# A fused recurrent and ternary FFN layer on eight cores: when the down weights of each block are loaded, signed and summed

**Profiler page.** One profiled execution on the slowest core, in us unless ns is written; L12 is line 12 of the kernel. 1 busy time (PEld: TensorE's weight loads), 2 busy tenths in 40 slices (PEclk: granted clock), 3 DMA queues, 4 the chain that ended last, 5 costly groups with the idle time before them and its releaser, 6 DMA issues.

```text
span 1724.7 us, 25595 instructions; the slowest of 8 cores (1714.4 to 1724.7 us)
## 1 busy us (share of the span) xinstructions
PE 1666.8 (97%) x8144; PEld 769.3 (45%) x8144; DVE 876.3 (51%) x1253; ACT 820.2 (48%) x1018; POOL 755.1 (44%) x492
## 2 busy tenths in 40 slices
PE   5999999999999989999999999999999999999998
PEld 2444444444444434444444444444444444444443
DVE  2444344335875376356337535733753663374367
ACT  1433333332446625654563564466366446635633
POOL 2000000000006976776584677658467656833610
PEclk9999999999999989999999999999999999999999
DMA  9866666651458935764673664556266456626704
GB/s 304 255 176 195 193 185 181 182 162 50 105 141 215 255 104 151 220 180 107 199 220 99 172 218 160 145 190 221 80 199 211 140 146 209 208 78 203 219 27 171
DMA packets 80194, 296.42 MB, mean 172 GB/s; under 512 B 9152, under 2 KB 9280, under 8 KB 79168
## 3 DMA queue, kind: packets, MB, share of 16 engines
q1 hardware_dynamic: 77760, 285.35, 55.9%
q0 software_dynamic: 2304, 9.44, 1.7%
HBM read 286.37 MB, written 8.39 MB: 171 GB/s over the span
## 4 chain that ended last, share of the span: by engine, by line
PE 81%; DMA 5%; issue 5%; DVE 5%; POOL 2%; ACT 1%; DVEq 0%; ACTq 0%; POOLq 0%; SPq 0%
PE PS L609 38%; PE PS L696 17%; PE PS L509 6%; PE PS L511 6%; PE PS L689 3%; PE PS L515 3%; PE PS L517 3%; PE PS L554 3%; DMA STG<-fd 2%; DMA XS<-xt 2%; PE PS L507 2%; DMA STG<-fu 1%; DVE AM L945 1%; DVE X L921 1%; DVE SP L1006 1%
## 5 line engine op out<-in xcount | busy, mean ns | idle before, releaser
L1029 DVE SCALAR_TENSOR_TENSOR X<-PS,RSD,X 128x512 f32<-128x512 f32 x336 | 241.8, 748 | 123.6 <-PE PS L696 117.5
L1211 ACT ACTIVATE A<-STG 128x1024 fp8e4<-128x1024 f32 x252 | 265.6, 1056 | 64.8 <-PE PS L609 48.6
L609 PE MATMUL PS<-XQ,S 128*128 128x512 f16 x992 | 236.0, 381 | 22.2 <-DVE PS L1107 19.0
L609 PE MATMUL PS<-XQ,A 128*128 128x512 f16 x976 | 230.8, 379 | 0.0
L609 PE MATMUL PS<-BT,A 128*128 128x512 f16 x976 | 229.2, 379 | 0.2 <-ACT PS L1288 0.2
L436 POOL TENSOR_TENSOR S<-AQ,AQ 128x1024 fp8e4<-128x1024 fp8e4 x1 | 3.8, 3762 | 506.7 <-ACT AQ L1211 506.7
L436 POOL TENSOR_TENSOR S<-A,A 128x1024 fp8e4<-128x1024 fp8e4 x61 | 122.4, 2006 | 213.1 <-ACT A L1211 213.1
L511 PE MATMUL PS<-XB,WT 128*128 128x512 bf16 x512 | 196.0, 383 | 0.0
L509 PE MATMUL PS<-XB,WT 128*128 128x512 bf16 x512 | 196.0, 383 | 0.0
L696 PE MATMUL PS<-WD,P 128*128 128x512 fp8e4 x672 | 165.3, 380 | 0.0
L609 PEld LDWEIGHTS PS<-XQ,S 128*128 128x128 fp8e4 x992 | 96.5, 98 | 143.0 <-issue 29.5
(11 more groups left out here) (118 smaller groups left out, 2245.7 us busy)
## 6 DMA issues: line engine op xcount, KB each, us to landing
STG<-fg SPq DMA_DIRECT2D x128, 512.0 KB, 5.0
STG<-fu SPq DMA_DIRECT2D x128, 512.0 KB, 5.2
STG<-fd SPq DMA_DIRECT2D x128, 512.0 KB, 5.7
STG<-wo SPq DMA_DIRECT2D x32, 512.0 KB, 8.2
STG<-wf SPq DMA_DIRECT2D x30, 512.0 KB, 7.1
STG<-wi SPq DMA_DIRECT2D x30, 512.0 KB, 6.3
STG<-wg SPq DMA_DIRECT2D x30, 512.0 KB, 8.4
XS<-xt POOLq DMA_DIRECT2D x16, 576.0 KB, 23.9
```

Of the source, the lines that this page charges most:

```text
L609: mm = tensor.matmul(bank(into), tile(weights, c), moving[:, :, c, :], start=(first and c == 0), stop=(c == 7), skip_group_check=True)
L1029: return vector.scalar_tensor_tensor(x2_part(t, o), bank(from_bank), RSD[:, t:t + 1], x2_part(t, o), ALU.mult, ALU.add)
L1211: scalar.activation(dst, STG[load % SLOTS][:], AF.Sign, saturate=False).then_inc(s_free, 1)
```

**Timings so far.**

| what | value |
|---|---|
| time, median of 3 runs | 1726.42 us (1725.03 to 1726.73) |
| the profiled execution: its own time, its span | 1726.26 us, 1724.7 us |
| spans of the eight cores | 1714.4 to 1724.7 us |
| mean granted TensorE clock of the cores | 0.993 to 0.996 |
| TensorE (PE) busy | 1666.8 us (97%) |
| VectorE (DVE), ScalarE (ACT), GpSimd (POOL) busy | 876.3, 820.2, 755.1 us |
| PE busy in 480 to 520, 520 to 560, 560 to 600, 600 to 640 us | 40.00, 38.91, 37.88, 32.40 us |
| granted clock in the same stretches | 1.00, 1.00, 1.00, 0.87 |
| DMA share in the same stretches | 0.49, 0.88, 0.91, 0.40 |

**Reference program.**

```python
# x: (8192, 2048)
i, f, g = x @ Wi.T, x @ Wf.T, x @ Wg.T
a = exp(log_sigmoid(f));  b = silu(i) * (1 - a)
h = linear_scan(a, b)                    # along the tokens
xg = h * silu(g)
y = xg * rsqrt(mean(xg**2) + 1e-5) * w_norm
x = layernorm(x + y @ Wo.T)

xq = round_to_int8_and_back(rms_norm(x)) # per row
p = silu(xq @ sign(W_g).T) * (xq @ sign(W_u).T)
x = layernorm(x + p @ sign(W_d).T)       # hidden size 8192
```

**Change tried.** Seven of the eight down tiles of the first block are loaded and signed in both halves during the Wo product, two halves for each of the first seven row tiles, behind the residual halves and gate or up signs of that row tile; the buffers are rearranged so that these tiles have room. The eighth follows in the first two sets. For the later blocks, five (before: eight) of the eight early halves are loaded and signed in the down product before, the other three in the first three sets of the block. GpSimd's down sums are placed behind other sets.

```diff
+DOWN_ORDER = (0, 4, 1, 5, 2, 6, 3, 7)
+EARLY = [(j, h) for h in range(2) for j in DOWN_ORDER[:7]]
+
+def down_of_row(t):
+    return EARLY[2 * t:2 * t + 2]
+
 FIRST_SETS = {3: (-2, 0), 4: (-1, 0), 5: (-2, 2), 6: (-1, 2)}
 for _t in range(NT):
     for _h in range(2):
         plan(L_X, (_t, _h), "x")
     if _t in FIRST_SETS:
         _i, _part = FIRST_SETS[_t]
         plan(L_A, (_i, _part), "s")
         plan(L_A, (_i, _part + 1), "s")
+    for _key in down_of_row(_t):
+        plan(L_WD, _key, "s")
 for _part in range(4):
     plan(L_A, (0, _part), "s")
-for _j in DOWN_ORDER[:4]:
-    plan(L_WD, (_j, 0), "s")
...
 def down_of_set(i):
     b, s = (i + 2) // NB, (i + 2) % NB
-    if b:
-        return [(NB * b + DOWN_ORDER[s], 1)]
-    if i < 2:
-        return [(DOWN_ORDER[4 + 2 * i + k], 0) for k in range(2)]
-    return [(DOWN_ORDER[2 * i - 4 + k], 1) for k in range(2)]
+    if b == 0:
+        return [(7, i)] if i < 2 else []
+    late = [(NB * b + DOWN_ORDER[s], 1)]
+    return late + [(NB * b + DOWN_ORDER[5 + s], 0)] if s < 3 else late
...
-            for _j in DOWN_ORDER:
+            for _j in DOWN_ORDER[:5]:
                 plan(L_WD, (_i + 3 + _j, 0), "s")
...
-        WD = at("WD", [128, NB * D], F8, r3 + 40960)
+        WD = [at(f"WD{j}", [128, D], F8, r5 + 2048 * j if j < 7 else r3 + 40960)
+              for j in range(NB)]
...
# SyncE: the same order as the plan above
                     signs(i, part)
                     signs(i, part + 1)
+                for j, h in down_of_row(t):
+                    down(j, h)
...
# GpSimd
-            for i in range(3):
-                sums(i)
-            for j in range(4):
-                down_sums(0, j, 0)
-                sums(3 + j)
-            down_sums(0, 0, 1)
-            gpsimd.wait_ge(v_ps4, 4)
-            for j in range(1, 4):
-                down_sums(0, j, 1)
-            for i in range(7, NW):
+            for i in range(NW):
                 sums(i)
                 b, s = i // NB, i % NB
+                if 1 <= i <= 4:
+                    down_sums(0, i - 1, 0)
+                if i == 5:
+                    down_sums(0, 0, 1)
+                if i == 6:
+                    gpsimd.wait_ge(v_ps4, 4)
+                    for j in range(1, 4):
+                        down_sums(0, j, 1)
                 if s == 7 and b + 1 < LAST:
-                    for j in range(4):
-                        down_sums(b + 1, j, 0)
-                if 1 <= b < LAST and s in (2, 4, 5):
-                    down_sums(b, (2, 4, 5).index(s), 1)
-                if 1 <= b < LAST and s == 6:
+                    down_sums(b + 1, 0, 0)
+                    down_sums(b + 1, 1, 0)
+                if b == 0 or b == LAST:
+                    continue
+                if s in (0, 2):
+                    down_sums(b, 2 + s // 2, 0)
+                if s in (3, 4):
+                    down_sums(b, s - 3, 1)
+                if s == 6:
                     gpsimd.wait_ge(v_ps4, 4 * b + 4)
+                    down_sums(b, 2, 1)
                     down_sums(b, 3, 1)
...
# ScalarE, row tile t of the Wo product
                     part(i, n)
                     part(i, n + 1)
+                for j, h in down_of_row(t):
+                    wd(j, h)
                 if 1 <= t < NT - 1:
                     rows_out(t - 1)
...
# ScalarE, in the down product
-                        if n in (5, 6):
-                            wd(i + 3 + DOWN_ORDER[3 * n - 13], 0)
...
-                            for j in DOWN_ORDER[3 * n - 12:3 * n - 10]:
+                            for j in DOWN_ORDER[2 * n - 8:min(2 * n - 6, 5)]:
                                 wd(i + 3 + j, 0)
```

More of the change, by code:

```diff
@@ L68 @@
         plan(L_A, (_i, _part + 1), "s")
+    for _key in down_of_row(_t):
+        plan(L_WD, _key, "s")
 for _part in range(4):
     plan(L_A, (0, _part), "s")
-DOWN_ORDER = (0, 4, 1, 5, 2, 6, 3, 7)
-for _j in DOWN_ORDER[:4]:
-    plan(L_WD, (_j, 0), "s")
 for _part in range(4):
@@ L99 @@
             plan(L_A, (_i + 2, 1), "s")
-        plan(L_WD, _down[0], "s")
+        if _down:
+            plan(L_WD, _down[0], "s")
         if _i + 2 < NW:
@@ L277, in build_nc @@
         r5 = r4 + 16384
-        WT1, WT2, WT4 = (at(f"WT_{n}", [128, 4 * HALF], F8, r5 + 4096 * i)
+        WD = [at(f"WD{j}", [128, D], F8, r5 + 2048 * j if j < 7 else r3 + 40960)
+              for j in range(NB)]
+        WT1, WT2, WT4 = (at(f"WT_{n}", [128, 4 * HALF], F8, r3 + 43008 + 4096 * i)
                          for i, n in enumerate((1, 2, 4)))
-        SP4 = [at(f"SP4{j}", [128, 512], F16, (r3 + 63488, r5 + 12288)[j // 2] + 1024 * (j % 2))
+        SP4 = [at(f"SP4{j}", [128, 512], F16, (r3 + 63488, r3 + 55296)[j // 2] + 1024 * (j % 2))
                for j in range(4)]
@@ L310, in wd_part @@
         def wd_part(j, o):
-            return WD[:, (j % NB) * D + 512 * o:(j % NB) * D + 512 * o + 512]
+            return WD[j % NB][:, 512 * o:512 * o + 512]
         def wt_part(wt, j, h):
@@ L373, in signs, with down @@
                 stage(L_A[i, part], src[2 * (i // 2 + 1) + part // 2, :, cols(part % 2)])
+            def down(j, h):
+                stage(L_WD[j, h], fd[j * 128:(j + 1) * 128, cols(h)])
             for t in range(NT):
@@ L381, in sync_program @@
                     signs(i, part + 1)
-            def down(j, h):
-                stage(L_WD[j, h], fd[j * 128:(j + 1) * 128, cols(h)])
+                for j, h in down_of_row(t):
+                    down(j, h)
             for part in range(4):
                 signs(0, part)
-            for j in DOWN_ORDER[:4]:
-                down(j, 0)
             for part in range(4):
@@ L397, in sync_program @@
                         signs(i + 2, 1)
-                    down(*of_set[0])
+                    if of_set:
+                        down(*of_set[0])
                     if i + 2 < NW:
@@ L410, in sync_program @@
                             signs(i + 2, part)
-                        for j in DOWN_ORDER:
+                        for j in DOWN_ORDER[:5]:
                             down(i + 3 + j, 0)
@@ L690, in d_mm @@
                                      P[:, k * T + 128 * t:k * T + 128 * t + 128],
-                                     WD[:, k * D + 512 * o:k * D + 512 * o + 512],
+                                     wd_part(k, o),
                                      start=(k == 0), stop=(k == NB - 1))
@@ L1226, in second_deviation, with wd @@
                                   bias=EPS[:, 1:2]).then_inc(s_s2, 1)
+            def wd(j, h):
+                if j >= NB and j % NB == 0:
+                    scalar.wait_ge(pe_d3, NB * (j // NB - 1) + 4 * h + 4)
+                sign(L_WD[j, h], WD[j % NB][:, HALF * h:HALF * h + HALF])
             def rows_out(t):
@@ L1260, in silu @@
                 scalar.activation(p_part(tile, half), src[:], AF.Silu).then_inc(s_silu, 1)
[L1262 to L1266, removed]
             def seed_y(i):
@@ L1322, in scalar_program @@
             part(0, 3)
-            for j in DOWN_ORDER[:4]:
-                wd(j, 0)
             silu(v_fg, 3, 0, 1, TG[1])
@@ L1349, in scalar_program @@
                     keep_p7(i + 1)
-                wd(*of_set[0])
+                if of_set:
+                    wd(*of_set[0])
                 if more and not apart:
```

**Estimate beforehand.** TensorE, busy for 97% of the span, was taken to bound the kernel: 1726.4 + 33 (late residual) + 1.5 (clock) - 22 (gain) = 1739 us. The forecast was 1738 us, between 1727 and 1752.

**Effect.** Run time went up by 1.5%.

The changed kernel takes 1751.3 us (median of four executions; 1749.65 to 1752.14 without one of 1809.91), the kernel before 1725.72 us in the same comparison. In some executions of a kernel the cores of one die or of both run at a lower clock for a long time; these count in the medians here, but not in the ratios, their intervals or the ranges. The ratio is 1.0146 with a 95% interval of 1.0126 to 1.0166: slower by about 25 us, of which the interval allows 22 to 29.

A forecast was written before the change was run, and what follows sets the result against it.

The forecast's parts named there:

- the clock, put at 1 or 2 us: End of the Wo product: idle TensorE may lower its clock once more, costing 1 or 2 us (1.5 in the sum).
- the gain, put at 22 us: Block ends and first block: shorter TensorE waits and less clock loss, less what six loads take back, about 22 us.
- The residual's lateness: Wo product, row tiles 3 to 6: next residual waits for a sign's slot, VectorE's add comes 8.2 us later, 33 in all.
- The claim that TensorE has no slack there: End of the Wo product: last quantization ends at 519.0, its transposes start at 519.29, so TensorE cannot hide the delays.
- The wait for VectorE's add: Block ends: TensorE's 19.0 us wait for the add behind the row sums was to shrink by 14 us.
- the wait for ScalarE's copy: Block ends: TensorE's 6.7 us wait for the copy behind late signs was to go almost whole, about 6 us.
- The further 4 us for the first block's sets and clock: First block: its DMA-bound sets and lowered clock (0.87) were to give another 4 us.
- The six loads in a set: Three sets a block: six loads instead of five may take back 1 or 2 us of the gain.

**Why the prediction was wrong.**

The prediction was 1738 us, about 12 us slower; measured was 25 us slower. The direction and the mechanism were right, two terms of the sum were off: the clock, put at 1 or 2 us, cost 8 to 11, and the gain, put at 22 us, was 17. That 1751 us still lies just inside the stated 1727 to 1752 is owed to the width of the range; nothing in the working priced the clock above 2 us. The main cause of the outcome is the order of the loads in the Wo product: in row tiles 3 to 6 the next tile's residual gets the staging slot of a sign that ScalarE makes only after the normalization. With the residual loaded past the slots and issued two row tiles ahead, all signs and loads of the change left in, the kernel took 1720.5 us instead of 1751.3.

- **The residual's lateness, four times 8.2 us, 33 us in all: held.** The idle times before VectorE's add were 8.4 to 9.6 us where there had been 0.4, the four delays of the add summed to 32.9 us, and the stretch from the start of the Wo product to the first set grew from 135.4 to 169.3 us on the slowest core, 33.9 us, to 164.4 on a core that kept its clock. The claim that TensorE has no slack there held too.
- **The clock after the waits, "1 or 2 us": this term was mis-sized.** With 176 useless matmuls put in the waits, and nearly the same schedule, the kernel took 1742.55 us, 7.9 us less by the medians (1750.45 without an execution of 1809.91) and 10.9 by the ratios to the kernel before (1.0146 and 1.0083), and every core had a clock of at least 0.996 in its profile. The kernel before had one wait of 7.0 us, with a clock of 0.87 in the 40 us around it. Five waits within 90 us, 17.0 us in all, did more: on four of eight cores the clock then stood at 0.81 for another 85 us of dense work, where those cores took 104.9 to 106.0 us for what the others did in 95.4 to 96.0, and only the slowest core counts. Waits of 5.5 us in three places, with the residual loaded past the slots but issued late, brought no such stretch: the clock was 0.994 or more on every core. The Trainium skill, page "TensorE: Matmul & The Clock Gate", part 1, section "Seeing it yourself", tells of a peak-current limiter that takes a whole die to 13/16 of the clock once three of its cores run dense matmuls, and holds it while the load lasts; the value agrees with the 0.81 here. The rest does not fit: all eight cores ran dense matmuls at 1.00 from 400 to 460 us, before the waits, and the clock was back at 1.00 near 642 us with the load unchanged. The low cores were two of each die in the profiled execution, a whole die in another one and six cores in a third. The measurement decides: here the state came with repeated stops of TensorE and stayed out where they were filled.
- **The gain of 22 us: too large by about 5.** With the waits filled the gain can be read apart from the clock: the first block 5.0 us shorter (102.1 to 97.1), six later blocks 12.0 (891.9 to 879.9), 17 us. The wait for VectorE's add fell from 19.0 to 7.8 us (I had given 14, it was 11.2), the wait for ScalarE's copy went (6.7, I had given 6). The further 4 us for the first block's sets and clock were mostly not there: of its 5.0 us, 3.6 are the shorter wait for the add, which leaves 1.4. The six loads in a set, put at 1 or 2 us, cost 2.2: TensorE's waits for GpSimd's sums in the later blocks, where there had been none.
- **The same six loads cost more with the residual loaded past the slots.** With it issued two row tiles ahead, TensorE waited 11.6 us in 16 places for GpSimd's sums (2.5 in 4 before), 9.3 of them in the later blocks, and six later blocks took 890.6 us on the slowest core, nearly the 891.9 of before. With the later blocks' part of the change alone the kernel took 1721.0 us, and with the sums moved but the three halves left where they were, 1715.8. So the moved sums are the gain. That the three moved halves cost anything there is not shown: by the ratios to the kernel before (0.9961, 0.9942 to 0.998, and 0.9941, 0.9918 to 0.9963) the difference is 3.5 us, with intervals that overlap. Why the six loads cost less in the changed kernel stays open. One reading is that its cores load at different times. In the mean over the cores, TensorE waited 1.2 us for these sums in the later blocks of the changed kernel, 1.2 with the waits filled and 2.1 with the later blocks' part alone; there the first down product, counted from each core's own start, begins 17, 7 and 5 us apart from core to core. With the residual past the slots, late or two row tiles ahead, it begins 2.7 and 2.5 us apart, and the waits are 6.5 and 6.0 us. No run isolated that.

The sum with the measured terms is 31.2 (the late residual, waits filled) - 17 (gain) + 8 to 11 (clock) = 22 to 25 us; measured were 25.

**What to carry to other kernels.**

In a ring of staging slots with one issue order, a load inherits the wait of whoever empties the slot it gets: for each load on the critical path, count back by the number of slots and ask when that one is consumed, before adding loads between. And when a change makes TensorE wait several times in a row, price the clock after the waits on the slowest core, not only the waits; a fill of useless matmuls tells the two apart in one run. A part of a change that only moves work (here GpSimd's sums) should be timed without its companions: it was worth 10 us, and the whole lost 25.

**What the runs showed of the hardware.**

After the repeated stops of TensorE in the Wo product, four of eight cores held a granted clock of 0.81 over 85 us in which TensorE was never idle for as much as 1 us, and went back to 1.00 near 642 us; 512-column matmuls started 0.263 us apart instead of 0.216. The other four, whose TensorE had stopped in the same way, were at 1.00 from 560 to 640 us. With six loads of 512 KB issued within about 5 us, the add that waited for the last pair started 12.7 us after that pair was issued; in the kernel before and in the changed one, where fewer loads were in flight, this took 5.3 to 6.6 us. A VectorE operation with both inputs in SBUF took 0.41 us alone and 2.23 us beside a GpSimd sum.
